# Causal attention stage: logits made twice in 32-row tiles, the second set with the keys on the partitions

### Which function is being tuned?

```python
h = _rmsnorm(x, ln1_w)
q = (h @ wq.T).reshape(Bx, Tx, NH, HD).transpose(0, 2, 1, 3)
k = (h @ wk.T).reshape(Bx, Tx, NKV, HD).transpose(0, 2, 1, 3)
v = (h @ wv.T).reshape(Bx, Tx, NKV, HD).transpose(0, 2, 1, 3)
cos, sin = _rope_tables(Tx)
q = q * cos + _rotate_half(q) * sin
k = k * cos + _rotate_half(k) * sin
k = jnp.repeat(k, NREP, axis=1)
v = jnp.repeat(v, NREP, axis=1)
scores = jnp.einsum('bhtd,bhsd->bhts', q, k) / jnp.sqrt(jnp.float32(HD))
scores = jnp.where(causal[None, None], scores, jnp.float32(-1e+30))
att = jax.nn.softmax(scores, axis=-1)
y = jnp.einsum('bhts,bhsd->bhtd', att, v).transpose(0, 2, 1, 3).reshape(Bx, Tx, Cx)
x = x + y @ wo.T
```

### What was edited?

The logits of a head are computed twice from operands of 32 rows: rows 0 to 15 hold the rotated queries or keys of a head, row 16 of the keys holds ones, and row 16 of the queries takes the negated maximum of each query. The first set has the queries on the partitions and only feeds the maxima; these are turned by TensorE and added into the queries. The second set has the keys on the partitions, comes out with the maximum already taken off, and goes through the exponential straight into the layout that the value product reads. The four heads of a sequence lie in four groups of 32 rows; in a tick the first set uses two groups and the second set the other two, and each of the four products writes a PSUM bank of its own. The value product has 32 columns for a head, four heads in four groups of columns, with a column of ones that gives the row sums. The fp32r splits, the turning of the probabilities and the apart copies of the queries are gone; the rotation is now a product with a table and a product that sums two halves. A tick `g` makes one of the three groups of query tiles (and of key tiles) for two heads; a sequence has 6 ticks, a pair 12, and its work spreads over 40.

```diff
+    NSEQ, TICKS, PAIR_TICKS = 4, 24, 12
+    START = 36
+    KEYS_AT, TURN_AT, WEIGH_AT, VALUES_AT, OUT_AT = 12, 18, 20, 27, 38
+    ROUNDS = PAIRS // 2
+    LOOPS = (PAIRS * PAIR_TICKS - START) // TICKS
+    LAST = (PAIRS - 1) * PAIR_TICKS + OUT_AT + 2
+    GROUPS = (((3, 0),), ((0, 0), (2, P)), ((1, 0),))
+    TURNED_GROUPS = (((0, 0),), ((3, 0), (1, P)), ((2, 0),))
...
+        vp = sb("value_cols", [P, TB, 2, NKV2, 32])
+        nm = sb("nmax", [P, TB, P])
+        pt = sb("prob", [P, NH2, WIDE])
+        osb = sb("weighed", [P, T])
...
+        slots = [ctx.enter_context(nc.psum_tensor(f"causal_slot{k}", [P, 2, T], F32)) for k in range(3)]
+        X = [ctx.enter_context(nc.psum_tensor(f"causal_spare{k}", [P, T], F32)) for k in range(2)]
...
+        SPARE = (((0, 0, "m", 1), (2, 0, "out", 0), (4, 0, "zq", 0), (5, 0, "zk", 0), (6, 0, "m", 0), (7, 0, "qs", 0), (8, 0, "qs", 1),
+                  (9, 0, "o", 1), (11, 0, "sums", 1)),
+                 ((0, 0, "ms", 0), (3, 0, "o", 0), (4, 0, "zq", 1), (5, 0, "zk", 1), (6, 0, "sums", 0), (7, 0, "ks", 0), (8, 0, "ks", 1),
+                  (10, 0, "v", 0)))
+        LAG = {"m": 1, "o": 2, "sums": 2, "out": 3, "ms": 0, "zq": 0, "zk": 0, "qs": 0, "ks": 0, "v": 0}
+        READ = {"m": (m_added, 2), "o": (o_copied, 2), "sums": (sums_logged, 2), "out": (added, 1), "ms": (logged, 1), "zq": (zq_made, 2),
+                "zk": (zk_made, 2), "qs": (q_made, 2), "ks": (k_made, 2), "v": (v_copied, 1)}
...
+            def keys_copied(i, n, q):
+                wait(act, ks_ps, i, 2 * n + q)
+                wait(act, tlogits, i, (2 * n + q - 4) * 6 + 5)
+                nc.scalar.activation(kr[n % 2][:, q, :], X[1][:, :], ACT.Identity, bias=par("one_row")).then_inc(k_made.sem, 1)
...
+            def exponentials(i, g):
+                s, k = divmod(g - WEIGH_AT, 6)
+                wait(act, tlogits, i, g - WEIGH_AT)
+                wait(act, o_ps, i, s - 2)
+                j, slot = 1 - k % 2, slots[(2 * g + 1) % 3]
+                for mt, at in TURNED_GROUPS[k // 2]:
+                    w = T - mt * P
+                    last = nc.scalar.activation(pt[s % 2][:, 2 * j:2 * j + 2, PACKED[mt]:PACKED[mt] + w], slot[:, :, at:at + w], ACT.Exp)
+                last.then_inc(exps.sem, 1)
...
+            def maximum(i, g):
+                s, k = divmod(g - KEYS_AT, 6)
+                wait(dve, logits, i, g - KEYS_AT)
+                if k == 0:
+                    wait(dve, m_ps, i, s - 2)
+                j, slot = k % 2, slots[2 * g % 3]
+                for t, at in GROUPS[k // 2]:
+                    heads = nm[s % 2][:, t, :].rearrange("p (h c) -> p h c", c=32)
+                    last = nc.vector.tensor_reduce(heads[:, 2 * j:2 * j + 2, HD2], slot[:, :, at:at + (t + 1) * P], AX, ALU.max,
+                                                   negate=True)
+                last.then_inc(maxes.sem, 1)
...
+            def queries_copied(i, n, q):
+                wait(dve, qs_ps, i, 2 * n + q)
+                wait(dve, tlogits, i, (2 * n + q - 4) * 6 + 5)
+                nc.vector.tensor_copy(qr[n % 2][:, q, :], X[0][:, :]).then_inc(q_made.sem, 1)
+            def maxes_added(i, s):
+                wait(dve, m_ps, i, s)
+                dst = qr[s // 2 % 2][:, s % 2, :]
+                nc.vector.tensor_tensor(dst, X[0][:, :], dst, ALU.add).then_inc(m_added.sem, 1)
...
+                regions = []
+                for t, at in group:
+                    w = T - t * P if turned else (t + 1) * P
+                    moving = slice(t * P, T) if turned else slice(0, w)
+                    diag = at if turned else at + t * P
+                    for b in range(2):
+                        rows = slice(32 * (2 * j + b), 32 * (2 * j + b + 1))
+                        nc.tensor.matmul(slot[:, b, at:at + w], left[rows, t * P:(t + 1) * P], right[rows, moving], start=True, stop=False)
+                    regions.append(diag)
+                    if (t, at) != group[-1]:
+                        masks(slot, diag, turned)
+                return regions[-1]
...
+            def masks(slot, diag, turned):
+                for b in range(2):
+                    last = nc.tensor.matmul(slot[:, b, diag:diag + P], ident_b[:, :], (maskt_b if turned else mask_b)[:, :], start=False, stop=True)
+                return last
+            def keys(i, g, weighing):
+                s, k = divmod(g - KEYS_AT, 6)
+                if k == 0:
+                    wait(pe, q_made, i, s)
+                    wait(pe, k_made, i, s)
+                if weighing:
+                    wait(pe, exps, i, g - 2 - WEIGH_AT)
+                else:
+                    wait(pe, maxes, i, g - 3 - KEYS_AT)
+                n, q = s // 2, s % 2
+                return tiles(i, qr[n % 2][:, q, :], kr[n % 2][:, q, :], slots[2 * g % 3], k % 2, GROUPS[k // 2], False, False)
+            def keys_turned(i, g, more):
+                s, k = divmod(g - WEIGH_AT, 6)
+                if k == 0:
+                    wait(pe, m_added, i, s)
+                if more:
+                    wait(pe, maxes, i, g - 1 - KEYS_AT)
+                else:
+                    wait(pe, exps, i, g - 3 - WEIGH_AT)
+                n, q = s // 2, s % 2
+                return tiles(i, kr[n % 2][:, q, :], qr[n % 2][:, q, :], slots[(2 * g + 1) % 3], 1 - k % 2, TURNED_GROUPS[k // 2], True, False)
...
+            def step(i, g, base=None):
+                n, r = divmod(g, PAIR_TICKS)
+                b_here, d_here = there(base, g - KEYS_AT, 6 * NSEQ), there(base, g - WEIGH_AT, 6 * NSEQ)
+                if b_here:
+                    diag = keys(i, g, there(base, g - 2 - WEIGH_AT, 6 * NSEQ))
+                if d_here:
+                    diagt = keys_turned(i, g, there(base, g - 1 - KEYS_AT, 6 * NSEQ))
+                if b_here:
+                    masks(slots[2 * g % 3], diag, False).then_inc(logits.sem, 1)
+                if d_here:
+                    masks(slots[(2 * g + 1) % 3], diagt, True).then_inc(tlogits.sem, 1)
+                for q, at in ((0, 6), (1, 0)):
+                    s = 2 * ((g - 18 - 6 * q) // PAIR_TICKS) + q
+                    if r == at and there(base, s, NSEQ):
+                        spare_free(pe, base, i, g, 0)
+                        wait(pe, maxes, i, 6 * s + 5)
+                        for t in range(TB):
+                            last = nc.tensor.transpose(X[0][:, t * P:(t + 1) * P], nm[s % 2][:, t, :], par("ident"))
+                        last.then_inc(m_ps.sem, 1)
...
+                for q, at in ((0, 3), (1, 9)):
+                    s = 2 * (n - 2) + q
+                    if r == at and there(base, s, NSEQ):
+                        spare_free(pe, base, i, g, 1 - q)
+                        wait(pe, exps, i, 6 * s + 5)
+                        wait(pe, v_copied, i, n - 2)
+                        for mt in range(TB):
+                            for hh in range(NH2):
+                                last = nc.tensor.matmul(X[1 - q][32 * hh:32 * (hh + 1), mt * P:T], vp[s // 2 % 2][:, mt, q, hh // 2, :],
+                                                        pt[s % 2][:, hh, PACKED[mt]:PACKED[mt] + T - mt * P], start=mt == 0, stop=mt == TB - 1)
+                        last.then_inc(o_ps.sem, 1)
...
+                if r in (7, 8) and there(base, n, 2):
+                    q = r - 7
+                    spare_free(pe, base, i, g, 0)
+                    wait(pe, zq_made, i, 2 * n + q)
+                    nc.tensor.matmul(X[0][:, :], par("sum_q"), zq[q][:, :], start=True, stop=True).then_inc(qs_ps.sem, 1)
+                    spare_free(pe, base, i, g, 1)
+                    wait(pe, zk_made, i, 2 * n + q)
+                    nc.tensor.matmul(X[1][:, :], par("sum_k"), zk[q][:, :], start=True, stop=True).then_inc(ks_ps.sem, 1)
...
```

More of the change, by code:

```diff
@@ L1928, in causal_stage @@
 def causal_stage(nc, dram):
[L1934 to L1960, removed]
+    NSEQ, TICKS, PAIR_TICKS = 4, 24, 12
[6 more added lines that the diff above has]
+    TURNED_GROUPS = (((0, 0),), ((3, 0), (1, P)), ((2, 0),))
+    PACKED = (0, T, 2 * T - P, 3 * T - 3 * P)
+    WIDE = 4 * T - 6 * P
     with ExitStack() as ctx:
@@ L1990, in causal_stage @@
[L1990 to L1999, removed]
@@ L2010, in causal_stage @@
[L2010 to L2016, removed]
@@ new lines, in causal_stage, with count @@
+        h_in, res_in, stored = sem("h_in"), sem("residual_in"), sem("stored")
+        passed, cleared, weighted, setup = sem("sync_passed"), sem("cleared"), sem("weights_normed"), sem("setup")
+        def count(name, per_seq):
+            return Count(sem(name), per_seq * NSEQ)
+        logits, maxes = count("logits", 6), count("maxes", 6)
+        tlogits, exps = count("turned_logits", 6), count("exps", 6)
+        squared, logged, rstd, xn_made = (Count(sem(n), 2) for n in ("squared", "logged", "rstd", "h_normed"))
@@ L2026, in prime, with there, index_of, spare_free @@
                 eng.sem_inc(c.sem, c.per_round)
```

(125 more changed lines are left out.)

400 lines of the change are left out of this document (147 added, 253 removed).

### What did one profiled run look like?

How to read it: one execution, slowest core, us unless ns; L and a number is a source line. 1 busy time by engine, 2 the same in 40 slices (tenths; PEclk the granted TensorE clock), 3 DMA queues, 4 the chain that set the end, 5 groups by cost and what they waited for, 6 DMA issues and landing times. The chain is left out here.

```text
span 7193.4 us, 98886 instructions
## 1 busy us (share of the span) xinstructions
PE 5819.4 (81%) x30511; PEld 4278.1 (59%) x30511; DVE 3943.7 (55%) x6302; ACT 3656.8 (51%) x6311; POOL 2274.3 (32%) x1421
## 2 busy tenths in 40 slices
PE   2445453899999999999999998894448888879999
PEld 1112132677777777777777776882126565568888
DVE  2554512455555555555555554655436666667777
ACT  1333331566666666666666664441146666654443
POOL 6667300544455554544445540001210000000000
PEclk9667676999999999999999999997769999989999
DMA  1111022111111111111111101000010000000000
GB/s 35 32 32 34 18 103 78 50 51 47 49 50 45 51 51 49 47 49 49 47 50 47 48 27 35 18 26 20 29 61 10 10 6 9 9 28 17 17 17 12
DMA packets 199224, 263.02 MB, mean 37 GB/s; under 512 B 79616, under 2 KB 84096, under 8 KB 198176
## 3 DMA queue, kind: packets, MB, share of 16 engines
q1 hardware_dynamic: 180048, 240.54, 11.2%
q0 software_dynamic: 18688, 17.07, 1.3%
HBM read 199.74 MB, written 58.00 MB: 36 GB/s over the span
## 5 line engine op out<-in xcount | busy, mean ns | idle before, releaser
L1278 DVE TENSOR_REDUCE attn_nmax<-attn_logits 128x1 f32<-128x512 f32 x1024 | 705.1, 689 | 1280.0 <-PE attn_logits L1384 1274.0
L1384 PE MATMUL attn_logits<-attn_psi_high,attn_fq_high 128*128 128x512 f32 (+1 forms) x3072 | 1322.7, 431 | 65.3 <-POOL attn_psi_low L1099 56.5
L1099 POOL TENSOR_TENSOR attn_psi_low<-attn_psi,attn_psi_high 128x1536 fp32r<-128x1536 f32 x256 | 893.9, 3492 | 1228.5 <-ACT attn_psi_high L1176 1228.5
L1384 PE MATMUL attn_logits<-attn_psi_high,attn_fq_low 128*128 128x512 f32 (+1 forms) x3072 | 1211.2, 394 | 0.0
L1384 PE MATMUL attn_logits<-attn_psi_low,attn_fq_high 128*128 128x512 f32 (+1 forms) x3072 | 1210.4, 394 | 0.0
L1186 ACT ACTIVATE attn_prob<-attn_logits,attn_nmax 128x512 f32<-128x512 f32 x1024 | 701.3, 685 | 825.0 <-DVE attn_nmax L1278 823.9
L1384 PEld LDWEIGHTS attn_logits<-attn_psi_high,attn_fq_high 128*128 128x128 f32 (+1 forms) x3072 | 578.4, 188 | 328.8 <-issue 124.3
L1264 DVE SCALAR_TENSOR_TENSOR attn_psi<-attn_fk,attn_coef_c,attn_psi 128x512 f32<-128x512 f32 (+1 forms) x768 | 699.4, 938 | 104.2 <-POOL attn_fk L1079 51.7
L1384 PEld LDWEIGHTS attn_logits<-attn_psi_high,attn_fq_low 128*128 128x128 f32 (+1 forms) x3072 | 576.8, 188 | 134.8
L1384 PEld LDWEIGHTS attn_logits<-attn_psi_low,attn_fq_high 128*128 128x128 f32 (+1 forms) x3072 | 583.4, 190 | 106.5 <-issue 15.1
L1335 PE MATMUL attn_turning<-sb_params_attn,attn_prob 128*128 128x128 f32 x4096 | 616.8, 272 | 5.8 <-ACT attn_prob L1186 2.9
(11 more groups left out here) (402 smaller groups left out, 10417.3 us busy)
## 6 DMA issues: line engine op xcount, KB each, us to landing
attn_raw<-qk SPq DMA_DIRECT2D x128, 128.0 KB
attn_raw<-qk SPq DMA_DIRECT2D x128, 112.0 KB
tokens<-qkv_qkv SPq DMA_DIRECT2D x16, 768.0 KB, 3.4
attn_raw<-qk SPq DMA_DIRECT2D x128, 96.0 KB
attn_raw<-qk SPq DMA_DIRECT2D x128, 80.0 KB
token_emb<-hash_tables,token_idx POOLq DMA_INDIRECT x512, 2.4
qk<-qkv_qk SPq DMA_DIRECT2D x16, 512.0 KB
attn_raw<-qk SPq DMA_DIRECT2D x128, 64.0 KB
```

Of the source, the lines that this page charges most:

```text
L1099: nc.gpsimd.tensor_tensor(psi_lo[g % 2][:, :, :], psi[g % 2][:, :, :], psi_hi[g % 2][:, :, :].bitcast(F32), ALU.subtract).then_inc(psi_low ...
L1278: nc.vector.tensor_reduce(nmax[:, g % 2, t:t + 1], L[t][:, :], AX, ALU.max, negate=True).then_inc(maxes.sem, 1)
L1384: last = nc.tensor.matmul(L[t][:, :], a[n % 2][0:w, c, tt], b[g % 2][0:w, c, :], start=c == 0 and b is psi_hi and a is fq_high, stop=c == ...
```

### How long did it take before?

| | |
|---|---|
| time, median of 3 | 7196.71 us (7194.78 to 7198.17) |
| the profiled execution | 7195.1 us, span 7193.4 us |
| granted TensorE clock, mean of the span | 0.916 |
| busy over the span: PE, DVE, ACT, POOL | 5819.4, 3943.7, 3656.8, 2274.3 us |
| first and last logit product of the causal stage | 5369.1 and 6354.8 us from the start |
| stretch from 5370 to 6370 us: PE, PEld, DVE, ACT, POOL busy | 811.71, 587.24, 664.60, 657.28, 81.64 us |

### Did it help?

Change in run time: -3.5%.

The changed kernel takes 6950.24 us (6942.09 to 6953.41, 4 runs) against 7197.44 us (7194.78 to 7202.23) before: the ratio is 0.9654, 95% interval 0.9637 to 0.9671, 247 us less. From its first product to its last instruction the stage went from 1019 us (5341.5 to 6360.8) to 769 us (5340.4 to 6109.2), 250 us less. The swiglu layer behind it took 816 us in place of 809 us in the two profiled executions.

What follows compares the result with a forecast made beforehand. TensorE was taken as the bound before and after: 18 us a sequence, 3.0 us a tick plus waits, 192 ticks of 3.3 us plus 40 us, a stage of about 670 us, 350 us less; 6845 us, between 6720 and 6990 us.

Steps and rivals of the forecast that it cites:

- the ticks: Steady part of the causal stage after the change: 192 ticks of 3.3 us, 630 us.
- the thin ticks at both ends: Start and end of the causal stage: 40 us on top of the 630 us of ticks.
- the swiglu layer behind the stage: Outside the causal stage, where the prediction said everything stays as it is.
- TensorE as the bound before: Causal stage before: bound by TensorE, 214 of 260 us busy; turning the probabilities, 6.6 us a sequence, would be gone.
- Four row groups share the array: Logit products: if row groups share the array, both sets cost 4.3 us a sequence at best.
- Logits of both sets at 6 us a sequence: TensorE's logit products, made twice in four row groups: 4.3 us a sequence at best, put at 6 us.
- Masks and changes of size at 4 us, values at 2.5 us: TensorE, a sequence: 32 masks and some 20 changes between 32-row and full products 4 us, value products 2.5 us.
- Projections, sums, outputs and maxima at 5.7 us: TensorE, a sequence: turned maxima 0.7 us; projections, sums and outputs 5 us.
- Waits of 0.2 to 0.4 us a tick: Waits between a set of logits and its readers, with only three slots turning, added to 3.0 us a tick.
- a remote danger: Lower clock in gaps, slow size changes, no row-group overlap: tick about 5.3 us, about 7235 us; chance of slower 0.04.
- some 18 us of work: TensorE's work a sequence: logits, masks and size changes, values, turned maxima, projections, sums and outputs; 3.0 us a tick.
- VectorE and ScalarE at 10 us a sequence each: Causal stage after: DVE 10 us a sequence, ACT about 10 us, so TensorE stays the bound.

### Why the prediction came out as it did

The kernel was forecast at 6845 us and takes 6950 us. The direction held; 350 us were forecast and 247 us came. Of the 105 us between forecast and measurement, 85 lie in the ticks (3.74 us each in place of 3.3), some 10 in the thin ticks at both ends (50 us in place of 40) and 7 in the swiglu layer behind the stage, which the forecast left as it was.

**The main cause of the gain is that TensorE no longer stands waiting for VectorE and ScalarE; its smaller load is the second part.** A sequence takes 22.5 us in place of 30.3. Of the 7.9 us, 4.6 are idle time of TensorE and 3.3 its work. Both were needed, since 24.8 us of work a sequence would not have fitted into 22.5. Before, each head went through maximum, exponential with row sum, turning, a high copy and a low part, handed to and fro between VectorE, ScalarE and TensorE, and the stage ran at 7.6 us a head with TensorE busy for 82%, VectorE and ScalarE for two thirds. Less load on TensorE alone was worth little: with 24 of 40 turned blocks a sequence left out the kernel before fell by 12 us. With VectorE's low part and its value product left out it fell from 7195 to 7074 us, with both left out by 163 us, and with the norm moved ahead by nothing. The change drops the turning and both parts at once and does two heads in one operation; VectorE and ScalarE are now 35 to 41% busy. Two things stay open. The 121 us of the low part are either a link less in each head's chain or a shorter queue on VectorE in front of what TensorE waits for (up to 53 us by the trace). And how the 84 us of the gain beyond the 163 are split was not measured.

**TensorE as the bound before: wrong.** The prediction read the busiest engine as the bound and counted 6.6 us a sequence of turned blocks as time won. Leaving out 24 of 40 of them moved the time by 12 us where 170 us would have followed. The sum came near all the same, because it compared whole stages, and after the change TensorE really is the bound: it is busy for 96%, and for 99% in the kernel with its gaps closed, which took 6854.6 us.

**Four row groups share the array: right, and needed.** Two products of 512 columns and two of 256 reach their mask 1.06 us after their start. With all logit products in one group the kernel took 7832 us, slower than before, in part because the clock fell to 0.53. With the gaps closed and the two sets forced into the same two groups the time rose by only 36 us. So it seems to be mostly the sharing between the two heads of a set that counts, though the two runs differ in the clock and in the order on ScalarE.

**Logits of both sets at 6 us a sequence: the term that was furthest off, 9.6 us measured.** The two sets of a tick are not equally wide, so side by side they need the wider of each, 3584 columns, which is 6.0 us already. To that comes the tail ahead of each mask. In 41 of some 125 ticks the second set also waits for a maximum, and the logits of such a tick take up to 1.76 us where they take 1.06 us side by side. Gaps and clock are not the reason: with the gaps closed and the clock at 1.00 the logits still took 9.5 us.

**Masks and changes of size at 4 us, values at 2.5 us: near.** Masks hold 3.3 us and values 2.1 us. With masks of 32 rows, which need no change between 32-row and full products, 96 us went, 3 us a sequence. The last pass of 512 columns begins 0.43 us ahead of such a mask and 0.53 us ahead of a full one, so a change costs about 0.1 us. The 96 us also hold the masks' own overlap and a clock that rose from 0.94 to 0.97. The Trainium skill, TensorEngine Tiling (Array Packing), Key Properties, says that a change of tiling mode drains TensorE. These runs agree, with that 0.1 us.

**Projections, sums, outputs and maxima at 5.7 us: the work right, 7.5 us measured.** The excess is gaps and clock: with ScalarE's small operations moved ahead it is 5.5 us.

**Waits of 0.2 to 0.4 us a tick: their size held, what came with them did not.** TensorE stood idle for 1.0 us a sequence, 0.17 us a tick. Hardly any of it was behind the readers of the logits: where the second set waited for a maximum, the first was mostly still running. TensorE stood for about 2 us a pair behind two ScalarE operations, the copy of the weighed values and the logarithm of the sums, that were queued behind exponentials. After such gaps the granted clock fell to its lower level at times (0.91 to 0.97 on average), and the term put nothing for that. With those operations moved ahead the clock was 1.00, the tick 3.33 us and the kernel took 6854.6 us, 96 us less. The prediction had the clock only as a remote danger.

**That 6854.6 us is so near to 6845 us is in part luck.** In that kernel TensorE works for nearly the whole 20.0 us of a sequence, where the forecast had some 18 us of work and 1.2 to 2.4 us of waits. Logits that cost 3.5 us too much were offset by masks that cost 1.3 us less than forecast and by waits that were all but gone.

**VectorE and ScalarE at 10 us a sequence each: near.** They are busy for 9.1 and 8.5 us of 22.5 us.

### What carries over to other kernels?

A stage whose busiest engine is at 82% with two others at two thirds may be bound by none of them: before counting an engine's work as time won, leave that work out and see. Once one engine is the bound, look at the order of every queue that frees a buffer for it: here two small operations behind large ones left gaps of 33 us, and moving them ahead brought 96 us, because the lower clock after some of the gaps went too. Products of 32 rows in different row groups ran beside each other here, and all in one row group cost 882 us more, the lower clock of that run included; what they lost was lost at the full-size masks between them and where the second set had to wait for a maximum.

### What was not expected of the hardware?

With every logit product in one row group TensorE was busy for 98% of the time and yet the granted clock was 0.53 to 0.63 throughout, against 0.91 to 0.97 with four groups and 1.00 with four groups and no gaps. With two products side by side in place of four at most, and no gaps, it stayed at 1.00. So records that fill the time did not by themselves keep the clock up. What made the difference between the runs was not taken apart further; the changed kernel, with more idle time than any of them (4%), had 0.94.
